# A recommendation tower on eight cores: layer 2 with x1 stationary and the field factor applied behind PSUM

## What was changed

Layer 2 is turned round. x1 of 128 columns (8 samples, a chunk) is stationary, and W1 streams past it, four fields x 128 outputs = 512 columns at a time, a quad, into one of five PSUM banks. Each quad then holds, for every column (sample, d) as a partition, the sum over maps for four fields. VectorE multiplies each field's 128x128 piece by x0 of that partition and adds it to one of two running sums, in one instruction. For 38 of the 128 quads, ScalarE writes the four scaled pieces to SBUF and GpSimd adds them up. x2 comes out already turned. The first chunk's 16 quads are one f32 matmul each; the other 112 are three f32r matmuls, from x1 and W1 split once into high and low parts. W1's low part is made by GpSimd, and x0f is held in one buffer instead of two. The sums of x2 over d are now made by TensorE at the end.

```diff
-L2_SPLIT = [4, 4, 3, 4] * 2
-FIRST_SPLIT = 4
...
+QUAD = BANK // MAPS
+QUADS = FIELDS // QUAD
+NQUADS = NCHUNKS * QUADS
+BLOCK_QUADS = CHUNKS * QUADS
+Z_BANKS = 5
+WHOLE_QUADS = QUADS
...
+POOL_QUADS = [1, 3, 6, 8, 11, 13]
+POOL_QUADS_AT = {0: [], 1: [7, 10, 13], NCHUNKS - 1: [1, 3, 5, 7, 9]}
+SCALED = 3
...
+L1_AT = [[16, 18, 20, 22, 24], [13, 16, 19, 22, 25], [8, 12, 16, 20, 24]]
+PRODUCT_AHEAD = 4
...
+        def sum_quad(n):
+            k = chunk_of(n)
+            first = dve_terms(k * QUADS)
+            if n % BLOCK_QUADS == 0:
+                dve.wait_ge(x0t_ready, n // BLOCK_QUADS + 1)
+            if n % QUADS == 0 and k >= 2:
+                dve.wait_ge(x2_ready, k - 1)
+            dve.wait_ge(quad_done, n + 1)
+            for f in range(QUAD):
+                term = dve_terms(n) + f
+                total = sums_dve[:, k % 2, f % 2, :]
+                if term >= first + 2:
+                    dve.wait_ge(dve_summed, term - 1)
+                nc.vector.scalar_tensor_tensor(total, quad_bank(n)[:, f * MAPS:(f + 1) * MAPS], scale_of(n, f),
+                                               total if term >= first + 2 else bias1[:, f, :], ALU.mult, ALU.add).then_inc(dve_summed, 1)
...
+        def finish_x2(k):
+            dve.wait_ge(dve_summed, all_terms(k))
+            both = sums_dve[:, k % 2, 0, :], sums_dve[:, k % 2, 1, :]
+            if all_steps(k) == all_steps(k - 1):
+                nc.vector.tensor_tensor(x2t[:, k, :], *both, ALU.add).then_inc(x2_ready, 1)
+                return
+            nc.vector.tensor_tensor(both[0], *both, ALU.add).then_inc(chunk_summed, 1)
+            dve.wait_ge(pool_summed, all_steps(k))
+            dve.wait_ge(chunk_summed, sum(all_steps(e) > all_steps(e - 1) for e in range(k + 1)))
+            nc.vector.tensor_tensor(x2t[:, k, :], both[0], sums_pool[:, k % 2, 0:MAPS], ALU.add).then_inc(x2_ready, 1)
...
+        def scale_quad(n):
+            at = pool_quads(n)
+            if at >= SCALED:
+                old = pool_quad(at - SCALED)
+                act.wait_ge(pool_summed, taken_at(old))
+            act.wait_ge(x0t_ready, n // BLOCK_QUADS + 1)
+            act.wait_ge(quad_done, n + 1)
+            for f in range(QUAD):
+                made = nc.scalar.mul(scaled[:, at % SCALED, f * MAPS:(f + 1) * MAPS], quad_bank(n)[:, f * MAPS:(f + 1) * MAPS], scale_of(n, f))
+            made.then_inc(scaled_ready, 1)
...
+        def quad(n):
+            c, s = n // BLOCK_QUADS, chunk_of(n) % CHUNKS
+            chunk = slice(s * P, (s + 1) * P)
+            if n >= Z_BANKS:
+                if by_pool(n - Z_BANKS):
+                    pe.wait_ge(scaled_ready, pool_quads(n - Z_BANKS + 1))
+                else:
+                    pe.wait_ge(dve_summed, dve_terms(n - Z_BANKS + 1))
+            if n < WHOLE_QUADS:
+                pe.wait_ge(x1_ready, 1)
+                pe.wait_ge(raw_in[first_field(n) * RAW_PIECES // FIELDS], 16)
+                nc.tensor.matmul(quad_bank(n), x1[:, chunk], quad_weights(w1_raw, n), start=True, stop=True).then_inc(quad_done, 1)
+                return
+            if n < 2 * QUADS:
+                pe.wait_ge(w_low_ready, first_field(n) * SPLIT_SLICES // FIELDS + 1)
+            if n % BLOCK_QUADS == 0 or n == WHOLE_QUADS:
+                pe.wait_ge(x1_high_ready, c + 1)
+            high, low = x1_high[:, c % 2, chunk], x1_low[:, c % 2, chunk]
+            nc.tensor.matmul(quad_bank(n), high, quad_weights(w1_high, n), start=True, stop=False)
+            nc.tensor.matmul(quad_bank(n), high, quad_weights(w1_low, n), start=False, stop=False)
+            if n % BLOCK_QUADS == 0 or n == WHOLE_QUADS:
+                pe.wait_ge(x1_low_ready, c + 1)
+            nc.tensor.matmul(quad_bank(n), low, quad_weights(w1_high, n), start=False, stop=True).then_inc(quad_done, 1)
...
+        def weights_low(n):
+            pool.wait_ge(w_high_ready, n + 1)
+            nc.gpsimd.tensor_tensor(weight_slice(w1_low, n), weight_slice(w1_raw, n), weight_slice(w1_high, n).bitcast(F32),
+                                    ALU.subtract).then_inc(w_low_ready, 1)
...
+        steps = 0
+        for n in range(NQUADS):
+            if n in ahead:
+                pool.wait_ge(dve_summed, dve_terms(n))
+                gather(*ahead[n])
+            k, at = chunk_of(n), pool_quads(n)
+            place, last = at - pool_quads(k * QUADS), pool_quads((k + 1) * QUADS) - 1
+            if not by_pool(n) or place == 0:
+                continue
+            total = sums_pool[:, k % 2, :]
+            if place > 1:
+                pool.wait_ge(pool_summed, steps)
+            elif k >= 2:
+                pool.wait_ge(x2_ready, k - 1)
+            pool.wait_ge(scaled_ready, at + 1)
+            nc.gpsimd.tensor_tensor(total, total if place > 1 else scaled[:, (at - 1) % SCALED, :], scaled[:, at % SCALED, :],
+                                    ALU.add).then_inc(pool_summed, 1)
+            steps += 1
+            if at == last:
+                for half in (2 * MAPS, MAPS):
+                    pool.wait_ge(pool_summed, steps)
+                    nc.gpsimd.tensor_tensor(total[:, 0:half], total[:, 0:half], total[:, half:2 * half], ALU.add).then_inc(pool_summed, 1)
+                    steps += 1
...
+        for g in GROUPS[:NGROUPS]:
+            product(g)
+        low_x1(0)
+        dve.wait_ge(bias1_in, 16)
+        for n in range(NQUADS):
+            if not by_pool(n):
+                sum_quad(n)
+            if n in PRODUCT_AT:
+                product(PRODUCT_AT[n])
+            if n - 1 in X1_AT:
+                low_x1(X1_AT[n - 1])
+            if n % QUADS == FINISH_AT and n >= QUADS:
+                finish_x2(chunk_of(n) - 1)
+        k = NCHUNKS - 1
+        finish_x2(k)
+        dve.wait_ge(gram_ps_done, 2 * k + 1)
+        for r in (2, 3):
+            nc.vector.tensor_copy(gram_of(k)[:, r % 2, r // 2], last_gram_ps[r].rearrange("h (a f) -> h a f", f=FIELDS)).then_inc(gram_by_dve, 1)
...
+        sp.wait_ge(w_low_ready, SPLIT_SLICES)
+        sp.wait_ge(quad_done, WHOLE_QUADS)
+        for n in range(PIECES):
+            fields = slice(n * FIELDS // PIECES, (n + 1) * FIELDS // PIECES)
+            sp.dma_start(w2[:, fields, :], ins["w2"][:, fields, :]).then_inc(w2_in[n], 16)
+        store_x0(2)
+        spread_x0(2)
+        store_x0(3)
+        spread_x0(3)
...
+        for n in range(NQUADS):
+            if n in GROUP_AT:
+                contract(GROUP_AT[n])
+            if n in X0T_AT:
+                turn_x0(X0T_AT[n])
+            if n >= QUADS and n % QUADS in GRAM_AT:
+                make_gram(chunk_of(n) - 1, [(0, 1), (2, 3)][GRAM_AT.index(n % QUADS)])
+            quad(n)
+        k = NCHUNKS - 1
+        pe.wait_ge(gram_copied, 2 * k)
+        pe.wait_ge(x0d_ready, NBLOCKS)
+        layer3(0, 0, 6)
+        pe.wait_ge(scaled_ready, pool_quads(NQUADS))
+        pe.wait_ge(dve_summed, dve_terms(NQUADS - 3))
+        for e in range(k):
+            sum_x2(e)
+        make_gram(k, (0, 1, 2, 3))
+        sum_x2(k).then_inc(sum2_filled, 1)
```

More of the change, by code:

```diff
@@ L26 @@
 KH1, KH2 = HID1 // P, HID2 // P
[L28 to L35, removed]
+SAMPLES = 16
+NBLOCKS = BATCH // SAMPLES
+COLS = SAMPLES * EMBED
+LOOKUPS = SAMPLES // 2
+CHUNKS = 2
+NCHUNKS = NBLOCKS * CHUNKS
+CHUNK_SAMPLES = P // EMBED
 BANK = 512
 HT, FT = 16, 8
-NI0, NI1, NJ = FIELDS // HT, MAPS // HT, FIELDS // FT
+NI0, NJ = FIELDS // HT, FIELDS // FT
 HALF = P // 2
-TILE_COLS = NJ * MAX_COLS
-RING = 3
-PART_COLS = TILE_COLS // 2
 PAIR = "pair"
@@ L51 @@
                [(0, 0, 6, 1, 2), (2, 1, 6, 1, 2)], [(0, 2, 4, 2, 2), (2, 2, 7, 1, 1), (3, 3, 6, 1, 1)], []]
-L2_SPLIT = [4, 4, 3, 4] * 2
-FIRST_SPLIT = 4
-class Group:
[L61 to L88, removed]
@@ L91, in the_order @@
[L91 to L108, removed]
@@ L111 @@
[L111 to L124, removed]
+L1_TILES = [t for g in L1_GROUPS for t in g]
+N_SECOND = sum(i != PAIR for i, _ in L1_TILES)
@@ new lines @@
+NGROUPS = len(L1_GROUPS)
+RING = 3
+GROUP_COLS = 4 * COLS
+QUAD = BANK // MAPS
[9 more added lines that the diff above has]
+PRODUCT_AHEAD = 4
+X1_AFTER, X0T_AFTER = 2, 4
+FINISH_AT, GRAM_AT = 3, (6, 9)
+RAW_PIECES, SPLIT_SLICES = 4, 8
+SLICE = FIELDS * MAPS // SPLIT_SLICES
@@ new lines, with __init__ @@
+class Group:
+    def __init__(self, c, x):
+        self.c, self.x, self.tiles, self.n = c, x, L1_GROUPS[x], c * NGROUPS + x
+        self.buf = self.n % RING
+        self.first, self.last = x == 0, x == NGROUPS - 1
+GROUPS = [Group(c, x) for c in range(NBLOCKS) for x in range(NGROUPS)]
+GROUP_AT = {(g.c - 1) * BLOCK_QUADS + L1_AT[g.c - 1][g.x]: g for g in GROUPS if g.c}
+PRODUCT_AT = {at - PRODUCT_AHEAD: g for at, g in GROUP_AT.items()}
+X1_AT = {(c - 1) * BLOCK_QUADS + L1_AT[c - 1][-1] + X1_AFTER: c for c in range(1, NBLOCKS)}
@@ new lines, with chunk_of, first_field, by_pool @@
+X0T_AT = {(c - 1) * BLOCK_QUADS + L1_AT[c - 1][-1] + X0T_AFTER: c for c in range(1, NBLOCKS)}
+def chunk_of(n):
+    return n // QUADS
```

(213 more changed lines are left out.)

411 lines of the change are left out of this document (131 added, 280 removed).

## What the kernel has to compute

```python
def _L0_rec_ref(input, W0, b0, W1, b1, W2, b2):      # input: (512, 64 fields, 16)
    x_vec = input
    outs = []
    for W, b in [(W0, b0), (W1, b1), (W2, b2)]:      # W0: (128, 64*64), W1 and W2: (128, 128*64)
        z = jnp.einsum('bhd,bfd->bhfd', x_vec, input)
        B, h, f, d = z.shape
        z = z.reshape(B, h * f, d)
        x_vec = jnp.einsum('oc,bcd->bod', W, z) + b[None, :, None]
        outs.append(x_vec.sum(axis=2))
    return jnp.concatenate(outs, axis=1)

e = jnp.stack([tbl_0[ids[:, 0]], ..., tbl_63[ids[:, 63]]], axis=1)
z = _L0_rec_ref(e, W0, b0, W1, b1, W2, b2)
h = jnp.concatenate([z, dense_ctx], axis=1)
h = jnp.maximum(h @ W_top1 + b_top1, 0.0)
h = jnp.maximum(h @ W_top2 + b_top2, 0.0)
y = h @ W_top3
```

## Baseline

| what | value |
|---|---|
| time before, median of 3 | 212.23 us (212.08 to 212.42) |
| profiled execution, its own time | 211.54 us |
| its span, slowest core | 209.7 us |
| TensorE matmul busy | 200.5 us, 96% |
| VectorE busy | 142.7 us, 68% |
| ScalarE busy | 54.8 us, 26% |
| GpSimd busy | 38.5 us, 18% |
| TensorE in the chain that ended last | 83% |

### One profiled run, no edit

One profiled execution on the slowest core, in us unless ns is written; L12 is line 12 of the kernel. 1 busy time (PEld: TensorE's weight loads), 2 busy tenths in 40 slices (PEclk: granted clock), 3 DMA queues, 4 the chain that ended last, 5 costly groups with the idle time before them and its releaser, 6 DMA issues.

```text
span 209.7 us, 3084 instructions; the slowest of 8 cores (207.2 to 209.7 us)
## 1 busy us (share of the span) xinstructions
PE 200.5 (96%) x1289; PEld 177.9 (85%) x1289; DVE 142.7 (68%) x149; ACT 54.8 (26%) x89; POOL 38.5 (18%) x36
## 2 busy tenths in 40 slices
PE   0999988999999999999999999999999999999995
PEld 0999975888888899889888988998898989888984
DVE  1044878977748799877697998776979987831200
ACT  3203370021200423443022243330314235321210
POOL 3730671003750003883000000000000000000000
PEclk9999996788888888888888888888888888889995
DMA  5975956364000463999106459400081000000000
GB/s 107 309 252 163 300 139 115 66 204 98 6 6 0 87 133 96 236 368 380 44 2 125 100 141 250 170 0 3 2 157 42 2 3 0 0 3 0 3 3 0
DMA packets 10478, 21.58 MB, mean 103 GB/s; under 512 B 1614, under 2 KB 7375, under 8 KB 9312
## 3 DMA queue, kind: packets, MB, share of 16 engines
q1 hardware_dynamic: 9440, 21.12, 37.3%
q0 software_dynamic: 1024, 0.26, 1.3%
HBM read 17.05 MB, written 0.39 MB: 83 GB/s over the span
## 4 chain that ended last, share of the span: by engine, by line
PE 83%; DMA 8%; POOL 3%; ACT 2%; issue 1%; DVE 1%; DVEq 0%; ACTq 0%
PE l_ps L618 53%; PE l_ps L626 7%; PE l_ps L625 7%; PE l_ps L633 7%; DMA w<-in_w_parts 5%; PE l_ps L676 4%; POOL emb L285 3%; DMA emb<-in_table,table_rows 2%; PE l_ps L692 2%; ACT w_high L495 2%; PE g_ps L704 2%; PE g_ps L665 1%; DMA ids<-in_ids 1%; DVE prod L415 1%; PE t_ps L651 1%
## 5 line engine op out<-in xcount | busy, mean ns | idle before, releaser
L618 PE MATMUL l_ps<-prod,w 128*128 128x256 f32 x446 | 123.1, 437 | 0.9 <-DVE prod L415 0.9
L618 PEld LDWEIGHTS l_ps<-prod,w 128*128 128x128 f32 x446 | 95.8, 221 | 17.6 <-issue 1.6
L415 DVE TENSOR_TENSOR prod<-x1h,x0f 128x2048 f32<-128x2048 f32 x30 | 68.4, 2287 | 7.6 <-DMA x1h<-x 4.4
L505 ACT ACTIVATE high<-prod 128x1024 fp32r<-128x1024 f32 (+1 forms) x28 | 28.1, 1002 | 95.1 <-DVE prod L415 54.2
L285 POOL DMA_INDIRECT emb<-in_table,table_rows x32 | 38.3, 1198 | 57.6 <-DVE prod L415 47.4
L454 DVE TENSOR_TENSOR low<-prod,high 128x1024 fp32r<-128x1024 f32 (+1 forms) x28 | 32.3, 1155 | 13.3 <-ACT high L505 12.6
L625 PE MATMUL l_ps<-high,w_high 128*128 128x256 f32 x105 | 35.4, 364 | 0.0
L626 PE MATMUL l_ps<-high,w_low 128*128 128x256 f32 x105 | 29.1, 304 | 0.0
L415 DVE TENSOR_TENSOR prod<-x0h,x0f 128x512 f32<-128x512 f32 (+1 forms) x40 | 21.0, 581 | 8.2 <-PE l_ps L618 4.7
L625 PEld LDWEIGHTS l_ps<-high,w_high 128*128 128x128 f32 x105 | 23.3, 222 | 1.2
L626 PEld LDWEIGHTS l_ps<-high,w_low 128*128 128x128 f32 x105 | 23.2, 221 | 1.1
(11 more groups left out here) (53 smaller groups left out, 70.7 us busy)
## 6 DMA issues: line engine op xcount, KB each, us to landing
w<-in_w SPq DMA_DIRECT2D x4, 1024.0 KB, 16.0
x1h<-x SPq DMA_DIRECT2D x30, 128.0 KB, 3.3
x0f<-x0f_dram SPq DMA_DIRECT2D x6, 512.0 KB, 7.2
w<-in_w_whole SPq DMA_DIRECT2D x2, 1088.0 KB
w<-in_w_parts SPq DMA_DIRECT2D x1, 1920.0 KB, 9.8
x0h<-x0h_dram SPq DMA_DIRECT2D x6, 256.0 KB, 6.4
w<-in_w_first SPq DMA_DIRECT2D x1, 1152.0 KB
w<-in_w_second SPq DMA_DIRECT2D x1, 1024.0 KB
```

The costliest lines, as they stand in the source:

```text
L415: return nc.vector.tensor_tensor(to(rows, first, count), left.unsqueeze(1).to_broadcast([right.shape[0], count, cols]), right, ALU.mult)
L505: nc.scalar.activation(high[:, g.split % 2, 0:n * g.cols], prod[:, g.buf, tile_cols(g, len(g.whole), n)], ACT.Copy).then_inc(high_ready, 1)
L618: mm = nc.tensor.matmul(sums_to(g), whole_weights(g, t), prod[:, g.buf, tile_cols(g, n, 1)], start=g.first and n == 0, stop=g.last and not ...
```

## On the chip

Run time went up by 8.5%.

| | before | after |
|---|---|---|
| time, median | 212.16 us (211.25 to 212.42) | 229.81 us (229.36 to 231.22) |
| ratio after / before | | 1.085 (95% interval 1.077 to 1.092) |
| profiled execution, its own time | 211.54 us | 229.36 us |
| spans of the eight cores | 207.2 to 209.7 us | 207.9 to 227.6 us |

The change made the kernel 8.5% slower; the forecast was 195 us. The cores, which lay within 2.5 us of each other, now lie up to 12 us apart: in the profiled execution cores 1, 3 and 5 took 224.7 to 227.6 us, cores 0, 2 and 4 took 215.8 to 217.8 us. Cores 6 and 7 ran at a higher granted clock in it (0.91 to 0.93 instead of 0.82) and are left out here, and of the experiment with x1's low part taken from PSUM one execution alone is undisturbed, whose 219.35 us is used (the other three, with two cores at a clock of 0.80, took 222.8 to 223.2 us).

What follows compares the result with a forecast made beforehand. Layer 2 was taken as bound by TensorE: x1 at 31 us + 138 us of work + 4 us of stalls = 173; with a tail near 20, span 193, time about 195 us, range 185 to 208.

Steps and rivals of the forecast that it cites:

- 4 us for stalls: Layer 2 on TensorE: 4 us added for stalls where products, new x0 tiles or the weight split come late.
- x1 at about 31 us: Start of layer 2: x1 there at about 31 us, 2 us ahead of before, lookups and layer 1 unchanged.
- 138 us of TensorE from the first quad to the last: Layer 2 on TensorE: f32 quads 16.8 us, split quads 89, layer 1 blocks 30, grams and transposes 2; 158 before.
- The small steps: Grams and transposes on TensorE within layer 2: about 2 us in all.
- At the same granted clock: Layer 2 on TensorE: 138 us against 158 us, taken at an unchanged granted clock.
- 193 us forecast for the span: Whole span: layer 2 ending at 173 us, plus a tail near 20 us.
- 2 us behind layer 2: Tail behind layer 2: 18.6 us before, claimed to stay near 20 us, its small steps only reordered.
- VectorE at 131 us: VectorE's load: multiply-adds 103 us, layer 1 products about 21, sums about 7; just under TensorE's 138 us.
- the way to slower that was named: VectorE multiply-adds at 0.40 us instead of 0.287: VectorE needs 172 us, time about 225 us; chance of slower 0.14.
- The waits for the sum two before: VectorE in layer 2: each multiply-add waits for the sum two before it, taking 0.40 us in the slower case.

## Review

### Why the prediction was wrong

The forecast was 195 us, from 212; the kernel took 229.8 us. The step that failed is its allowance of 4 us for stalls, which let VectorE and GpSimd work side by side at no cost: on the slowest core TensorE stood for 19.7 us. Of the 20 us that it counted saved on TensorE (138 us for 158) some 12 are there: with GpSimd's arithmetic left out TensorE was busy for 145.4 us from the first quad to the last, on an undisturbed core.

**Main cause: GpSimd's arithmetic shut VectorE out.** The forecast priced VectorE's and GpSimd's instructions one by one and let them run side by side. But the change gave GpSimd arithmetic on SBUF: eight subtractions of 2.34 us for the weight split, and sums of 1.28 us. While these ran, VectorE's instructions with two SBUF tensor inputs stood still. On the slow cores VectorE's 0.42 us subtraction for x1's low part took 15.7 to 18.9 us, and TensorE stood for 9.7 to 15.15 us with all five banks full (cores 1, 3 and 5); on cores 0, 2 and 4 three products took 5.1 to 6.1 us instead of 1.35, and TensorE stood for some 4 us (4.09 on core 2). Reading one of the subtraction's operands from PSUM, with one guard added, cut it to 0.48 us and the kernel to 219.35 us. Pacing the weight split by VectorE's progress gave 219.8 us, earlier lookups on top 216.6 us, and taking GpSimd's arithmetic away on top of both 211.6 us. So of the 18.2 us between 229.8 and 211.6, in this order, about 15 us went with GpSimd's arithmetic and some 3 us with the lookups. This is what made the kernel slower than before. The 16.6 us by which 211.6 still lies above the forecast are other terms of it: mainly the gram steps and a late x1, below.

The Trainium skill states this rule (page "SBUF — State Buffer", section "Who interferes with whom" and the table of the section "Summary: rules for kernel authors"): a VectorE instruction with two SBUF inputs contends with a GpSimd instruction that reads SBUF, the later one is blocked until the first finishes, and a VectorE instruction with at most one SBUF input, outside the 2-port perf modes, does not contend. The trace agrees on which instructions are held: the multiply-adds, with one operand in PSUM, kept 0.262 us each beside GpSimd. It goes beyond the page on how long: the hold lasted through eight GpSimd instructions in a row, 18.85 us, not one of 2.34 us.

**"x1 at about 31 us".** It held on cores 0, 2, 4 and 5 of the profiled execution (first quad at 31.0 to 31.5 us). On cores 1 and 3 x1 came at 36.4 and 33.9 us. On core 1 TensorE had waited 2.2 us for looked-up rows of the first block. The other 3 us, on both cores, stand in front of the instruction that writes x1: ScalarE was idle for 5.8 us there, for 2.6 to 2.8 us on the other cores, and the trace names no releaser of this core. In the profiled execution of every kernel tried two cores show this (5.0 to 6.0 us idle), and with GpSimd's arithmetic left out they set the time. The cause is open, and no run was made for it.

**"138 us of TensorE from the first quad to the last".** Quads and layer 1 were sized rightly: 16 f32 quads took 17.1 us for 16.8, an f32r matmul of 512 columns 0.263 us for 0.265, four layer 1 matmuls 2.10 us as before. The small steps were not: 14 gram steps cost 0.49 us each and 0.22 us more in the matmul behind, 10 us together where the forecast put 2. Without GpSimd's arithmetic an undisturbed core needed 148 us (31.9 to 180.1), of which 2.6 us were waits.

**"4 us for stalls".** On the slowest core TensorE stood for 19.7 us within layer 2: 10.8 for VectorE behind the weight split, 6.3 for block 2's x0 tiles, 2.3 for a gram copy, and small ones. The tiles come late because their lookups are strung out over chunk 1 (72.7 to 98.3 us on this core), and the store and the load behind them take 11 us. Moving the lookups alone brought no more than 1.3 us (228.5 us): GpSimd's sums then held the same products, and the long hold before them stayed.

**"At the same granted clock".** In the steady part it was 0.81, as before. Behind each of the three long stalls of the slowest core (3.0 us for x1, 10.8 and 6.3 us) TensorE ran at 0.50 for some microseconds, so four layer 1 matmuls took 3.75 us instead of 2.10.

**The sum, on the slowest core.** 193 us forecast for the span, plus 6 us of late x1 (first quad at 36.9 us for 31), plus 15.7 us of stalls above the allowance (19.7 - 4), plus 8 us of gram steps, plus 2 us behind layer 2 (21.7 us from 205.9 to 227.6, for 20) are 224.7 of 227.6 us; the other 3 us are of the size of the lower clock behind the stalls: from the first quad to the last it was 0.79 on average, and 0.81 would have saved some 4 of 169 us (an estimate).

**VectorE at 131 us, and the way to slower that was named.** A multiply-add took 0.262 us back to back, less than the 0.287 of the forecast, and far from the 0.40 that would have made the kernel slower. The waits for the sum two before cost nothing that the trace shows. It ended slower for a reason that the forecast did not name.

### What to carry to other kernels

Before arithmetic in SBUF goes to GpSimd, list VectorE's instructions with two SBUF tensor inputs that can fall into the same time, and see which of them TensorE waits for; a burst of GpSimd instructions back to back can hold one for the whole burst. An operand left in PSUM took the instruction out of this here, and breaking the burst shortened the hold to about one GpSimd instruction. Where cores that do the same work spread apart, compare the row of one instruction across them (min, median and max) first: a 0.42 us instruction with a maximum of 18.9 us pointed to the cause at once.

### What the runs showed of the hardware that was not expected

- Issue order did not protect VectorE: on core 5 its subtraction is recorded from 31.42 us and GpSimd's first from 31.54 us, and VectorE's still ended last, at 50.27 us.
- Between eight GpSimd subtractions in a row (18.44 us, 2.3 us each) VectorE's waiting instruction did not get in. With the weight split paced, where GpSimd's eighth subtraction waited for VectorE, VectorE's three products took 3.74 us instead of 1.35: they were held for about one subtraction.
- GpSimd's lookups did not show this: without GpSimd's arithmetic three products took 1.35 us though a lookup of 1.49 us ran beside them.
